# Fillers up to the arrival of X, and the end of the first linear attention in two halves, in an eight-core transformer kernel

### What does this kernel compute?

```python
mod = (silu(c) @ wmod).reshape(8, 6, 1, -1)            # six vectors per layer
sa, ca, ga, sb, cb, gb = (mod[:, 0], ..., mod[:, 5])
ga = (2 * (ga >= 0) - 1) * maximum(abs(ga), 0.25)       # gb in the same way
h = layernorm(x) * (1 + ca) + sa
Q, K = elu(h @ Wq + bq) + 1, elu(h @ Wk + bk) + 1       # 8 heads of 16
KV = einsum('nshd,nshv->nhdv', K, (h @ Wv + bv) / L)
Z = 1 / (einsum('nlhd,nhd->nlh', Q, K.sum(axis=1)) + 1e-6)
x = x + ga * einsum('nlhd,nhdv,nlh->nlhv', Q, KV, Z) * L
h = layernorm(x) * (1 + cb) + sb
logits = einsum('btd,des->btes', groups_of_16(h), controller) + tie
perm = logits == max(logits over the group)
sel = einsum('btd,btes->besd', groups, perm)
inter = relu(sel @ f1 + bias) @ f2                      # 64 small experts
x = x + gb * einsum('besd,btes->btd', inter, perm)
```

### What was edited?

- TensorE runs 17 fillers instead of 12 before it waits for X, 1 instead of 4 before the attention, none instead of 4 before the first modulation products. In the feed-forward part 3, 2 and 4 fillers become 1, 0 and 1. The zeros come from one memset on VectorE instead of two on GpSimd.
- The end of the attention (denominator, numerator, Ln, Exp) goes half by half, and the second half of the Q step (relu) is done on ScalarE and added on VectorE after the masks.
- The first two layer norms write each half of h as soon as that half is normalized.
- The gates of layer 0 are made after K instead of before it; two steps of the rotary angles move from ahead of the first layer norm to ahead of the second.
- The 18 modulation products of layers 1 to 3 are spread otherwise: in the attention's end 2 instead of 6, in the second layer norm 4 instead of 6, in the feed-forward part 12 in three places instead of 6 in one.

```diff
 WARM = {
-    "ln x_in": 12, "first 0": 4, "a0 0": 4, "ln1.2 square 0": 2, "f0 0": 9, "f0 1": 3, "f0 2": 2, "f0 4": 4, ...
+    "ln x_in": 17, "a0 0": 1, "ln1.2 square 0": 2, "f0 0": 9, "f0 1": 1, "f0 4": 1, ...
...
-        zerosb = sb("zerosb", [128, 128], BF16)
+        zerosb = zerosb_wide[:, 0:128]
...
         def ln_dve(dve, th, n, dst, scale, shift):
+            by_half = th == 1 and n <= 2
+            if th == 1 and n == 1:
+                first_scales_dve(dve)
             for v in range(2):
                 dve.wait_ge(sem(f"ln_std{th}"), at(f"ln_std{th}", 2 * n - 1 + v))
                 nc.vector.tensor_tensor(s[:, half_of(v)], b[v], r[:, half_of(v)], ALU.mult)...
-            if th == 1 and n == 1:
-                first_scales_dve(dve)
+                if by_half:
+                    shifted(v)
...
         def a0_pe(pe):
-            for which, (lhs, banks_of, name) in enumerate(((ksm, A0_SUM, "a0_sum"), (kvm, A0_OUT, "a0_out"))):
-                pe.wait_ge(sem("a0_kvm"), at("a0_kvm", which + 1))
-                for half in range(2):
-                    nc.tensor.matmul(ps[banks_of[half]][:, 0:256], lhs[:, 0:128], Q0[:, half_of(half)], ...)
+            for half in range(2):
+                for which, (lhs, banks_of) in enumerate(((ksm, A0_SUM), (kvm, A0_OUT))):
+                    pe.wait_ge(sem("a0_kvm"), at("a0_kvm", 3 if half else which + 1))
+                    nc.tensor.matmul(ps[banks_of[half]][:, 0:256], lhs[:, 0:128], Q0[:, half_of(half)], ...)
             loaded(pe, "wmod_in")
-            mod_pe(pe, [1])
+            mod_pe(pe, [1], 4, 6, False)
...
         def a0_act(act):
+            act.wait_ge(sem("a0_kf"), at("a0_kf"))
+            nc.scalar.activation(t0[:, half_of(1)], ps[Q_BANKS[1]][:, 0:256], ACT.Relu, bias=vec("L0_attn_bq"))...
             log_exp_tables()
             for half in range(2):
                 ... Ln of this half
-            for half in range(2):
                 ... Exp of this half
...
         def a0_dve(dve):
             ... K of both halves
+            mod_gates_dve(dve, [0], 1)
-            ... relu of both halves of Q, then min and add of both halves
+            ... relu, min and add of half 0 of Q
             ... ksm, kvm (the masks by head)
+            dve.wait_ge(sem("a0_tq"), at("a0_tq"))
+            nc.vector.scalar_tensor_tensor(out=Q0[:, half_of(1)], in0=e0[:, half_of(1)], scalar=1.0, in1=t0[:, half_of(1)], ...)
...
         def f0_pe(pe):
-            mod_pe(pe, [3])
+            mod_pe(pe, [2])
+            mod_pe(pe, [3], 0, 2, False)
             warm("f0 1")
...
             warm("f0 2")
+            mod_pe(pe, [3], 2, 4, False)
...
+            mod_pe(pe, [3], 4, 6)
             warm("f0 4")
...
         def first_pe(pe):
             ln_pe(pe, 1, 2, X, "ln_x1", 1)
-            mod_pe(pe, [2])
+            mod_pe(pe, [1], 0, 4)
...
         def first_gates_dve(dve):
-            mod_gates_dve(dve, [0], 1)
...
         @block.vector
         def _(dve):
+            nc.vector.memset(zerosb_wide[:], 0.0).then_inc(sem("zeros_made"), 1)
```

More of the change, by code:

```diff
@@ L404, in warm @@
             for _ in range(WARM.get(key, 0)):
-                nc.tensor.matmul(ps[place["bank"]][:, 0:256], zerosb[:], zerosb_wide[:], start=True, stop=True)
+                nc.tensor.matmul(ps[place["bank"]][:, 0:256], zerosb, zerosb_wide[:], start=True, stop=True)
         def fill(bank, n):
             for _ in range(n):
-                nc.tensor.matmul(ps[bank][:, 0:256], zerosb[:], zerosb_wide[:], start=True, stop=True)
+                nc.tensor.matmul(ps[bank][:, 0:256], zerosb, zerosb_wide[:], start=True, stop=True)
         def ln_banks(th):
@@ L449, in ln_dve, with shifted @@
             b, s, r = ln_banks(th), (sq, sq2)[th - 1], (rstd, rstd2)[th - 1]
+            by_half = th == 1 and n <= 2
+            if th == 1 and n == 1:
+                first_scales_dve(dve)
+            def shifted(v):
+                dve.wait_ge(sem(f"ln_norm{th}"), at(f"ln_norm{th}", 2 * n - 1 + v))
+                nc.vector.tensor_scalar(dst[:, half_of(v)], s[:, half_of(v)], scale, shift, ALU.mult, ALU.add).then_inc(sem(f"ln_h{th}"), 1)
             for v in range(2):
@@ L452, in ln_dve @@
                 nc.vector.tensor_tensor(s[:, half_of(v)], b[v], r[:, half_of(v)], ALU.mult).then_inc(sem(f"ln_norm{th}"), 1)
-            if th == 1 and n == 1:
-                first_scales_dve(dve)
-            for v in range(2):
-                dve.wait_ge(sem(f"ln_norm{th}"), at(f"ln_norm{th}", 2 * n - 1 + v))
-                nc.vector.tensor_scalar(dst[:, half_of(v)], s[:, half_of(v)], scale, shift, ALU.mult, ALU.add).then_inc(sem(f"ln_h{th}"), 1)
+                if by_half:
+                    shifted(v)
+            if not by_half:
+                for v in range(2):
+                    shifted(v)
             dve.wait_ge(sem(f"ln_h{th}"), at(f"ln_h{th}", 2 * n))
@@ L508, in a0_pe @@
             i.then_inc(sem("a0_outer"), 1)
-            for which, (lhs, banks_of, name) in enumerate(((ksm, A0_SUM, "a0_sum"), (kvm, A0_OUT, "a0_out"))):
-                pe.wait_ge(sem("a0_kvm"), at("a0_kvm", which + 1))
-                for half in range(2):
-                    nc.tensor.matmul(ps[banks_of[half]][:, 0:256], lhs[:, 0:128], Q0[:, half_of(half)], start=True, stop=True).then_inc(sem(name), 1)
+            for half in range(2):
+                for which, (lhs, banks_of) in enumerate(((ksm, A0_SUM), (kvm, A0_OUT))):
+                    pe.wait_ge(sem("a0_kvm"), at("a0_kvm", 3 if half else which + 1))
+                    nc.tensor.matmul(ps[banks_of[half]][:, 0:256], lhs[:, 0:128], Q0[:, half_of(half)], start=True, stop=True).then_inc(sem("a0_end"), 1)
             loaded(pe, "wmod_in")
-            mod_pe(pe, [1])
+            mod_pe(pe, [1], 4, 6, False)
         def a0_act(act):
@@ L525, in a0_act @@
                 nc.scalar.activation(e0[:, half_of(half)], ps[Q_BANKS[half]][:, 0:256], ACT.Exp, bias=vec("L0_attn_bq")).then_inc(sem("a0_eq"), 1)
+            act.wait_ge(sem("a0_kf"), at("a0_kf"))
+            nc.scalar.activation(t0[:, half_of(1)], ps[Q_BANKS[1]][:, 0:256], ACT.Relu, bias=vec("L0_attn_bq")).then_inc(sem("a0_tq"), 1)
             log_exp_tables()
             for half in range(2):
-                act.wait_ge(sem("a0_sum"), at("a0_sum", half + 1))
-                nc.scalar.activation(e0[:, half_of(half)], ps[A0_SUM[half]][:, 0:256], ACT.Ln, bias=k("eps")[:, 2:3]).then_inc(sem("a0_log"), 1)
-            for half in range(2):
-                act.wait_ge(sem("a0_log"), at("a0_log", half + 1))
+                act.wait_ge(sem("a0_end"), at("a0_end", 2 * half + 1))
+                nc.scalar.activation(e0[:, half_of(half)], ps[A0_SUM[half]][:, 0:256], ACT.Ln, bias=k("eps")[:, 2:3]).then_inc(sem("a0_z"), 1)
+                act.wait_ge(sem("a0_z"), at("a0_z", 2 * half + 1))
                 nc.scalar.activation(e0[:, half_of(half)], e0[:, half_of(half)], ACT.Exp, scale=-1.0).then_inc(sem("a0_z"), 1)
@@ L542, in a0_dve @@
             dve.wait_ge(sem("a0_kf"), at("a0_kf"))
[L543 to L552, removed]
+            mod_gates_dve(dve, [0], 1)
+            dve.wait_ge(sem("a0_eq"), at("a0_eq", 1))
+            nc.vector.tensor_scalar(t0[:, half_of(0)], ps[Q_BANKS[0]][:, 0:256], vec("L0_attn_bq"), 0.0, ALU.add, ALU.max).then_inc(sem("vector1"), 1)
+            dve.wait_ge(sem("vector1"), step("vector1"))
+            nc.vector.scalar_tensor_tensor(out=Q0[:, half_of(0)], in0=e0[:, half_of(0)], scalar=1.0, in1=t0[:, half_of(0)], op0=ALU.min, op1=ALU.add).then_inc(sem("vector1"), 1)
+            dve.wait_ge(sem("vector1"), step("vector1"))
             loaded(dve, "a0_masks_in")
@@ L556, in a0_dve @@
             nc.vector.tensor_tensor(kvm[:, 0:128], ps[OUTER][:, 0:128], k("same16"), ALU.mult).then_inc(sem("a0_kvm"), 1)
+            dve.wait_ge(sem("a0_tq"), at("a0_tq"))
+            nc.vector.scalar_tensor_tensor(out=Q0[:, half_of(1)], in0=e0[:, half_of(1)], scalar=1.0, in1=t0[:, half_of(1)], op0=ALU.min, op1=ALU.add).then_inc(sem("a0_kvm"), 1)
+            dve.wait_ge(sem("a0_kvm"), at("a0_kvm"))
             for half in range(2):
                 c = half_of(half)
-                dve.wait_ge(sem("a0_out"), at("a0_out", half + 1))
-                dve.wait_ge(sem("a0_z"), at("a0_z", half + 1))
+                dve.wait_ge(sem("a0_end"), at("a0_end", 2 * half + 2))
+                dve.wait_ge(sem("a0_z"), at("a0_z", 2 * half + 2))
                 nc.vector.tensor_tensor(t0[:, c], ps[A0_OUT[half]][:, 0:256], e0[:, c], ALU.mult).then_inc(sem("vector1"), 1)
@@ L2404, in rope_angles_dve, with rope_reduced_dve @@
             dve.wait_ge(sem("prep"), prep())
+        def rope_reduced_dve(dve):
+            a2 = ang.rearrange("p a b -> p (a b)")
             nc.vector.tensor_scalar(q2, angt, 12582912.0, None, ALU.add).then_inc(sem("prep"), 1)
@@ L2408, in rope_angles_dve @@
             dve.wait_ge(sem("prep"), prep())
-        def rope_reduced_dve(dve):
```

(10 more changed lines are left out.)

### Where does the old version spend its time?

How to read it: one execution, slowest core, us unless ns; L and a number is a source line. 1 busy time by engine, 2 the same in 40 slices (tenths; PEclk the granted TensorE clock), 3 DMA queues, 4 the chain that set the end, 5 groups by cost and what they waited for, 6 DMA issues and landing times.

```text
span 314.6 us, 5912 instructions; the slowest of 8 cores (309.2 to 314.6 us)
## 1 busy us (share of the span) xinstructions
PE 291.9 (93%) x2355; PEld 168.5 (54%) x2355; DVE 186.9 (59%) x506; ACT 143.5 (46%) x253; POOL 39.1 (12%) x102
## 2 busy tenths in 40 slices
PE   7989999999899988998999999999998888999985
PEld 4877796378675444423333653444653321479663
DVE  2445537486566867777661366864367994346753
ACT  2243235166434564477787324321374597331130
POOL 8200000400000007233434000000000000001000
PEclk9999999999999999999999999999999999999999
DMA  6999219300054007610000030000043200000000
GB/s 155 313 312 297 53 19 315 135 25 2 4 188 140 0 11 190 167 36 1 2 1 2 18 115 0 2 0 0 1 132 124 81 0 2 0 3 0 2 1 33
DMA packets 14654, 22.68 MB, mean 72 GB/s; under 512 B 3831, under 2 KB 12249, under 8 KB 13914
## 3 DMA queue, kind: packets, MB, share of 16 engines
q1 hardware_dynamic: 14336, 22.16, 23.1%
q10 hardware_dynamic: 290, 0.14, 0.2%
HBM read 18.89 MB, written 4.46 MB: 74 GB/s over the span
## 4 chain that ended last, share of the span: by engine, by line
PE 69%; DVE 17%; ACT 5%; issue 4%; DMA 3%; POOL 1%; SPq 0%; DVEq 0%; ACTq 0%; POOLq 0%
PE banks L405 9%; PE banks L1492 5%; PE banks L1452 4%; DVE small L1673 4%; PE banks L425 3%; PE banks L429 3%; PE banks L1759 2%; PE banks L1760 2%; PE banks L1502 2%; DVE banks L1670 2%; PE banks L1474 2%; DMA earlier<-in_earlier 2%; DMA const<-in_const 1%; PE banks L619 1%; PE banks L633 1%
## 5 line engine op out<-in xcount | busy, mean ns | idle before, releaser
L405 PE MATMUL banks<-zerosb_wide,zerosb 128*128 128x256 bf16 x394 | 55.9, 280 | 1.7 <-POOL zerosb_wide L2549 1.3
L405 PEld LDWEIGHTS banks<-zerosb_wide,zerosb 128*128 128x128 bf16 x394 | 37.6, 101 | 16.3 <-issue 7.1
L1670 DVE CUSTOM_DVE_ANT_0 banks<-banks,const 128x128 f32<-128x128 f32 (+3 forms) x64 | 30.4, 515 | 12.3 <-PE banks L1452 11.7
L1573 ACT ACTIVATE wide<-banks 128x1024 f32<-128x1024 f32 (+3 forms) x44 | 34.2, 792 | 6.3 <-PE banks L1474 5.5
L1452 PE MATMUL banks<-tiles 128*128 128x512 bf16 (+4 forms) x96 | 27.6, 330 | 6.5 <-DVE small L1670 3.5
L1492 PE MATMUL banks<-wide 128*64 128x512 f32 (+3 forms) x128 | 23.6, 455 | 0.0
L1452 PEld LDWEIGHTS banks<-tiles 64*128 64x128 bf16 (+1 forms) x96 | 8.1, 94 | 28.9 <-DVE small L1670 12.1
L1474 PE MATMUL banks<-tiles 128*128 128x512 bf16 (+4 forms) x96 | 21.9, 329 | 0.9 <-ACT tiles L1573 0.4
L1673 DVE TENSOR_REDUCE small<-banks 128x1 f32<-128x512 f32 x32 | 20.0, 683 | 2.8 <-PE banks L1452 2.7
L439 ACT ACTIVATE sq<-banks 128x256 f32<-128x256 f32 x18 | 6.9, 384 | 29.4 <-PE banks L425 29.0
L1630 POOL TENSOR_SCALAR_AFFINE_SELECT wide<-wide 128x256 f32<-128x256 f32 x32 | 12.6, 407 | 21.3 <-ACT wide L1573 20.8
(11 more groups left out here) (508 smaller groups left out, 549.7 us busy)
## 6 DMA issues: line engine op xcount, KB each, us to landing
tiles<-image SPq DMA_DIRECT2D x20, 128.0 KB, 2.9
f<-in_L_ffn_f SPq DMA_DIRECT2D x1, 2048.0 KB, 15.6
f<-in_f_down SPq DMA_DIRECT2D x1, 2048.0 KB, 21.8
turned<-in_f_turned SPq DMA_DIRECT2D x1, 1728.0 KB, 8.2
wide<-in_wmod SPq DMA_DIRECT2D x1, 1152.0 KB, 9.3
f<-in_stack_const SPq DMA_DIRECT2D x1, 1152.0 KB, 10.3
wide<-in_mask SPq DMA_DIRECT2D x1, 1024.0 KB, 5.0
image<-tiles SPq DMA_DIRECT2D x4, 192.0 KB, 2.9
```

Source lines behind the costliest of these rows:

```text
L405: nc.tensor.matmul(ps[place["bank"]][:, 0:256], zerosb[:], zerosb_wide[:], start=True, stop=True)
L1573: nc.scalar.activation(exp_tile(width, t)[:, :, o:T], banks[:, t_banks(t), o:T], ACT.Exp).then_inc(sem("att_exp"), 1)
L1670: nc.vector.tensor_tensor_reduce(ps[S_BANK[half]][:, 0:L], ps[S_BANK[half]][:, 0:L], k("causal")[:, T - L:T], 1.0, -3.0e38, ALU.add, ALU.m ...
```

### What were the times without the change?

| | before |
|---|---|
| time, median of 3 | 329.93 us (316.54 to 344.63) |
| time of the profiled execution | 316.35 us |
| its span, slowest core (all eight) | 314.6 us (309.2 to 314.6) |
| TensorE matmul busy | 291.9 us, 93% |
| VectorE / ScalarE / GpSimd busy | 59% / 46% / 12% |
| fillers (L405) | 394 matmuls, 55.9 us busy |
| chain of waits by engine | TensorE 69%, VectorE 17%, ScalarE 5%, DMA 3% |

### Did it help?

Change in run time: -1.4%.

| | before | changed |
|---|---|---|
| time of the profiled execution | 316.35 us | 312.03 us |
| span, slowest core (all eight) | 314.6 us (309.2 to 314.6) | 310.3 us (308.0 to 310.3) |
| span, middle of the eight | 310.8 us | 308.6 us |
| fillers | 394, 55.9 us busy | 385, 53.8 us busy |

The ratio of the changed kernel to the kernel before is 0.9857, 95% interval 0.9814 to 0.9899. The medians over all executions, 323.24 us before and 320.47 us changed, hold executions that were disturbed on one die and are not compared. So the change makes the kernel 1.1 to 1.4% faster.

A forecast was written before the change was run, and what follows sets the result against it. TensorE was taken to hold the chain of waits to the end of the first linear attention, at half speed until near 17 us. Terms of -6.4 us on 316.35, less 0.8, gave -5.6: 310.8 us, range 306 to 324.

The forecast's parts named there:

- The sum: Whole kernel: terms of -6.4 us on 316.35, less some 0.8 for surfacing waits, give -5.6 and 310.8 us.
- Within 2%, the most likely class: Whole kernel: time changes by under 2%, chance 0.56; faster by over 2% had 0.40, slower 0.04.
- Low speed up to 17 us, then from about 7 us: -3.7 us: Kernel start: 17 fillers bring early fast TensorE; modulation -0.9, K, V and bias products -2.1, layer norm's rest -0.7.
- Removed fillers, 1.5 us: Chain of waits: four fillers ahead of the modulation save 0.85 us, three of four ahead of the attention 0.66.
- The upper level, once reached, is kept: Ahead of the expert matmuls: TensorE fast from about 7 us, with no later fall there counted in the sum.
- its way to end slower: Expert matmuls: thinner feed-forward fillers let TensorE fall to slow speed, 7.7 us double, about 320 us; slower had chance 0.04.
- End in two parts and Q step, 0.9 us: End of first attention: first quotient starts a Ln and an Exp earlier, -0.6 us; Q step on ScalarE, -0.3.
- Modulation products of later layers, -0.4 and +0.3: Feed-forward part: products only change places; four of six ahead of the fillers -0.4 us, more in permutation waits +0.3.
- Shifting h by halves and moving the gates, -0.3: Ahead of K: shifting h by halves and moving the gates' steps behind K together give -0.3 us.
- 0.8 us for waits that surface later: Whole kernel: some 0.8 us of the gain is lost to waits that surface behind a faster TensorE.

The follow-up runs named there:

- the first comparison: The whole change against the kernel before, beside the two profiles: ratio 0.9857 (0.9814 to 0.9899), profiled executions 312.03 against 316.35 us.
- the second: The changed kernel as it is, again beside the kernel before on one chip, 12 executions against 16: ratio 0.9892, 311.43 against 314.97 us.

### Why was the prediction partly wrong?

The main cause of the gain is the moment at which TensorE reaches its upper clock level on the slowest of eight cores. With the 17 fillers and their earlier zeros alone the kernel gained 2.4 us (311.80 against 314.18 us on average, ratio 0.992); with all the rest of the change and without them it gained 0.2 us (ratio 0.999). The whole change gave 3.5 us beside 16 executions of before (ratio 0.9892) and 4.3 us between the two profiles (312.03 against 316.35).

- **The sum.** The prediction added up to 5.6 us less and 310.8 us (its terms make 6.5 us, not 6.4, ahead of the 0.8 that it takes off). The profiled execution took 312.03 us, the others 310.5 to 312.1. The direction held; the size was too large, 5.6 us against 3.5 to 4.5. Within 2%, the most likely class, is where 1.1 to 1.4% lies. Two steps failed, and together they hold most of the gap: one slow core was taken for all eight, and the price of the removed fillers at the lower level was added to a gain that takes TensorE out of the lower level.
- **Low speed up to 17 us, then from about 7 us: -3.7 us.** The prediction read K, V and modulation products at half speed on the slowest core and concluded that TensorE turns fast only near 17 us. That was the first step that failed: it holds for one core of eight. The others were fast from about 5 us (cores 1 and 6) or from 8 to 10 us. The slowest core is a draw among eight: before, such a late core turned up in 12 of 31 and in 10 of 16 executions and made them 3.3 us longer (about 316.2 against 312.9). The executions of before in the first comparison (316.3 to 316.5 us) were all of this kind, which may be why its ratio showed a larger gain than the second. So the term was worth 2.4 us on average and not 3.7, although a core that is no longer late gains more: 31.5 us from the first mean product to the expert matmuls before, 26.6 at most with the 17 fillers alone. The expected rise by about 7 us came: in the six traces with 17 fillers the mean products took 1.03 to 2.05 us, so on some cores still at half speed, and the modulation products 1.02 to 1.05 us on all 48 cores. The Trainium skill's page "TensorE: Matmul & The Clock Gate", Part 1, says that the chip's activity window "doesn't reset when your kernel starts", and gives the point of the rise as varying by about half a microsecond. The traces agree that it varies, but by far more: from about 5 to 17 us on the eight cores of one execution.
- **Removed fillers, 1.5 us.** This was the second step that failed. The term was right for a core at the lower level and worth nothing at the upper one. On a late core, with the fillers gone and the 17 not there, K started 6.61 us after the first mean product instead of 8.10, 1.49 us sooner. On a core at the upper level K follows h, which VectorE and ScalarE make: put back in the changed kernel, the fillers cost 0.2 us to the expert matmuls and nothing measurable in time (311.33 against 311.43 us). The prediction added both gains, and no core could have both. They had also kept the stretch dense: in the changed kernel without the 17 fillers all 10 executions had a core that read as late, against 12 of 31 before.
- **The upper level, once reached, is kept.** The prediction had a loss of speed only as its way to end slower, in the expert matmuls. It came earlier: on the changed kernel's slowest core the granted clock was 0.51 from 10.9 to 14.3 us, after 2.0 us of mostly one-column products with TensorE busy for 1.77. That costs about 0.9 us of an execution (311.8 against 310.9 us on average, 7 executions of 12). With four more fillers ahead of K, no core fell in 12 executions; with one filler there and the end of the attention as before, on the same chip, one fell in 9 of 9. So it is shown that the fillers there prevent the fall. What decides which core falls is not: two others with the same products and 1.79 us busy kept the upper level in the same execution. The Trainium skill's page "TensorE: Matmul & The Clock Gate", section "HAM oscillation", ties the fall to long idle gaps of TensorE. This trace differs: the longest idle time that it gives for TensorE between the first mean product and the fall is 0.25 us, a wait for h.
- **End in two parts and Q step, 0.9 us.** About right: 0.4 to 0.8 us on cores at the upper level when both were undone, by the trace compared with.
- **Modulation products of later layers, -0.4 and +0.3.** The rows fit: last half of X to the logits went from 4.96 us (core 1 before) to 4.57 (core 5 changed), logits to experts from 7.36 to 7.59. No run changed these products alone.
- **Shifting h by halves and moving the gates, -0.3.** No run changed these alone.
- **0.8 us for waits that surface later.** Too much: two cores of eight waited 0.3 and 0.4 us for the first expert weights, and from the expert matmuls to the end it is 278.0 to 278.2 us before and 278.1 to 278.6 us changed.

Two cores at the upper level from the start show what the work itself gained: 26.2 us from the first mean product to the expert matmuls before, 25.3 changed. The other 5.3 us of the late core's 31.5 were clock, but only the slowest core counts, and the next slowest of the eight before stood at 311.1 us against its 314.6.

### What carries over to other kernels?

Where the time is that of the slowest of several cores, look at all of them before summing on one: here they differed by 5 us over the same instructions, which was a matter of clock, and what that is worth is how often a late core turns up. A filler in the chain of waits has one price at the lower level and another at the upper: a change that raises the level early cannot also be paid for the fillers at the old price. Here the fillers ahead of the first data were worth 2.4 us, and taking out later ones gave nothing once TensorE was fast. Before removing fillers, see whether the stretch still keeps TensorE busy with wide products; here the saved 0.2 us bought a fall of the clock that cost 0.9 in 7 executions of 12.

### What did the runs show of the hardware?

- The granted clock of the records starts at 1.00 and does not show the lower level at the start: before, eight 128x128 fp32 products took 1.92 us at 13.04 us with 1.00 granted, against 1.06 on other cores. It does show a later fall (0.51 from 10.9 to 14.3 us, with the same 1.92 us). At this kernel's start the level had to be read from durations.
- Identical programs on eight cores of one chip reached the upper level at about 5, at 8 to 10, and at 17 us. The latest did so with TensorE counted as busy for all of the ten microseconds before, with one-column products, fillers, bias and matrix products.
- The fall came after TensorE was busy for 1.77 of 2.00 us with one-column products, a filler and bias matmuls, and no idle time over 0.25 us; other cores with the same rows did not fall.
